# A two-layer graph network on one core: the rounds of both edge stages written out instead of looped

## The diff under test

`rounds` loses its loop and its last argument: every full round is called with an integer, so that every count, address and slice in it is a constant, on SyncE, TensorE, ScalarE and VectorE in both stages.

```diff
@@ -67,15 +67,11 @@
     return rnd, slot
 
 
-def rounds(eng, n_groups, body, drain, peel=1):
-
+def rounds(eng, n_groups, body, drain):
 
     full, rest = n_groups // U, n_groups % U
-    for rnd in range(min(peel, full)):
+    for rnd in range(full):
         body(rnd, range(U), 0)
-    if full > peel:
-        with eng.Fori(peel, full) as rnd:
-            body(rnd, range(U), 0)
     if rest:
         body(full, range(rest), 0)
     if drain:
@@ -1404,7 +1400,7 @@
...
-            rounds(sp, k.groups, body, 0, 4)
+            rounds(sp, k.groups, body, 0)
...
-            rounds(pe, k.groups, body, 3, 3)
+            rounds(pe, k.groups, body, 3)
...
-            rounds(act, k.groups, body, 2, 4)
+            rounds(act, k.groups, body, 2)
...
-            rounds(dve, k.groups, body, 3, 4)
+            rounds(dve, k.groups, body, 3)
...
-            rounds(sp, k.groups, body, 0, 4)
+            rounds(sp, k.groups, body, 0)
...
-            rounds(pe, k.groups, body, 4, 4)
+            rounds(pe, k.groups, body, 4)
...
-            rounds(act, k.groups, body, 5, 3)
+            rounds(act, k.groups, body, 5)
...
-            rounds(dve, k.groups, body, 5, 4)
+            rounds(dve, k.groups, body, 5)
```

## The program it belongs to

```python
# layer 0, h = relu(layernorm(x))
msg_in = concat([h[src], h[dst], edge_attr], -1)            # 200000 x 384
m = relu(msg_in @ msg_W1 + b1) @ msg_W2 + b2
agg = segment_sum(m, dst, N)
u = relu(concat([h, agg], -1) @ upd_W1 + ub1) @ upd_W2 + ub2
x = x + layer_norm(h + u) * gamma + beta
# layer 1, h = relu(layernorm(x)), with a self loop on each node
z = leaky_relu(x_l[src] + x_r[dst], 0.2)                     # heads x 32
e = einsum('ehc,hc->eh', z, att)
alpha = softmax of e over the edges of one dst
out = segment_sum(alpha * x_l[src], dst)
x = x + elu(out + bias)
```

## Baseline

| | before |
|---|---|
| time, median of 3 | 5387.18 us |
| profiled execution, its own time | 5359.59 us |
| profiled execution, span | 5357.7 us |
| instructions in the trace | 115591 |
| busy: TensorE / weight loads | 3637.7 us (68%) / 2569.8 us (48%) |
| busy: GpSimd / VectorE / ScalarE | 2988.5 us (56%) / 2065.3 us (39%) / 1796.1 us (34%) |
| granted TensorE clock, mean | 0.696 |
| instruction fetches (queues q8 and q14) | 32 and 60 packets, 0.52 and 0.49 MB |
| chain that ended last | TensorE 41%, "another core or an unknown queue" 23%, "issue" 21%, VectorE 7% |

### One profiled run, no edit

The page is one execution under the profiler, slowest core; times in us unless marked ns, Lnnn a source line. Parts: engine busy times, 40 slices in busy tenths (PEclk is TensorE's granted clock), DMA queues, the critical chain, the costliest instruction groups (busy, mean ns, idle before and its releaser), DMA issues.

```text
span 5357.7 us, 115591 instructions
## 1 busy us (share of the span) xinstructions
PE 3637.7 (68%) x30835; PEld 2569.8 (48%) x30835; DVE 2065.3 (39%) x7747; ACT 1796.1 (34%) x4374; POOL 2988.5 (56%) x3167
## 2 busy tenths in 40 slices
PE   4766666666666666666675777777767777777776
PEld 3655555555555555555553444444444444444444
DVE  3232333323323322322333444444444444444445
ACT  3222222222222222222223444444444444444444
POOL 5555555555555555555554555555555555556554
PEclk7666767667667666666667777777777666777677
DMA  5333333333333333333332222222222222222221
GB/s 141 110 103 98 101 103 100 104 95 102 100 99 102 100 97 100 100 97 101 104 93 61 68 68 67 67 67 66 67 67 67 67 67 67 68 67 68 67 67 49
DMA packets 397851, 456.11 MB, mean 85 GB/s; under 512 B 156421, under 2 KB 296931, under 8 KB 397759
## 3 DMA queue, kind: packets, MB, share of 16 engines
q1 hardware_dynamic: 297263, 249.90, 16.8%
q0 software_dynamic: 100096, 205.00, 15.2%
q10 hardware_dynamic: 400, 0.20, 0.0%
HBM read 434.70 MB, written 20.07 MB: 85 GB/s over the span
## 4 chain that ended last, share of the span: by engine, by line
PE 41%; another core or an unknown queue 23%; issue 21%; DVE 7%; DVEq 4%; ACT 3%; DMA 1%; ACTq 0%; POOL 0%; SPq 0%; POOLq 0%
PE bank L2186 8%; PE bank L1452 6%; PE bank L2179 4%; PE bank L2167 4%; PE bank L2196 3%; PE bank L2177 3%; PE bank L2199 3%; PE bank L1443 2%; PE bank L1454 2%; PE bank L1462 2%; DVEq L1549 2%; PE bank L1469 1%; ACT t_a_row L2235 1%; PE bank L1471 1%
## 5 line engine op out<-in xcount | busy, mean ns | idle before, releaser
L840 POOL DMA_INDIRECT m_ring<-tab_a,src_t x1564 | 1487.1, 951 | 1264.9 <-DVE m_pre L1545 831.2
L840 POOL DMA_INDIRECT t_ring<-tab_l,src_t x1564 | 1481.6, 947 | 1040.2 <-remote 594.9
L1452 PE MATMUL bank<-w,m_attr_t 128*128 128x128 f32 x3128 | 822.2, 395 | 86.4 <-ACT m_attr_t L1497 34.1
L1452 PEld LDWEIGHTS bank<-w,m_attr_t 128*128 128x128 f32 x3128 | 706.2, 278 | 160.8 <-issue 110.3
L2186 PE MATMUL bank<-t_zt,att_wn 128*128 128x512 f32 x782 | 654.8, 935 | 41.6 <-DVE t_zt L2295 41.6
L2223 ACT ACTIVATE t_a_edge<-bank 128x512 f32<-128x512 f32 x391 | 233.6, 597 | 1297.2 <-remote 1029.8
L1462 PE MATMUL bank<-m_hid,m_hot 128*32 128x129 f32 x3128 | 220.7, 365 | 641.9 <-DVE acc L1554 491.4
L2179 PE MATMUL bank<-ident,t_ring 128*128 128x128 f32 x1564 | 455.2, 352 | 256.1 <-issue 254.2
L2177 PE MATMUL bank<-t_hot_t,t_win 96*128 96x128 bf16 x1564 | 390.0, 259 | 301.1 <-issue 291.4
L1545 DVE TENSOR_TENSOR m_pre<-bank,m_ring 128x512 f32<-128x512 f32 x391 | 269.4, 689 | 665.5 <-PE bank L1454 345.7
L1502 ACT ACTIVATE m_hid<-m_pre 128x512 f32<-128x512 f32 x391 | 246.6, 631 | 762.0 <-DVE m_pre L1545 580.4
(11 more groups left out here) (253 smaller groups left out, 5773.0 us busy)
## 6 DMA issues: line engine op xcount, KB each, us to landing
m_ring<-in_edge_attr_dram SPq DMA_DIRECT2D x390, 256.0 KB
m_row<-dst_rows SPq DMA_DIRECT2D x391, 128.0 KB
t_row<-dst_rows SPq DMA_DIRECT2D x391, 128.0 KB
m_ring<-tab_a,src_t POOLq DMA_INDIRECT x1564
t_ring<-tab_l,src_t POOLq DMA_INDIRECT x1564
m_win<-tab_b SPq DMA_DIRECT2D x391, 24.0 KB
t_win<-tab_r SPq DMA_DIRECT2D x391, 24.0 KB
tab_b<-n_b SPq DMA_DIRECT2D x47, 96.0 KB
```

Of the source, the lines that this page charges most:

```text
L840: pool.indirect_dma_start(out=r.got[u][0:rows, j, :], out_offset=None, in_=table, in_offset=bass.IndirectOffsetOnAxis(ap=k.src_t[0:rows, g ...
L1452: pe.matmul(p_hid[q % 2][:, e], lhsT=attr_t[q % 2][:, e], rhs=k.w1[:, 2, :], start=True, stop=False)
```

## Timing with the edit

The edit saved 5.7% of the run time.

The kernel took 5077.73 us, median of 9 runs, against 5382.03 us before (10 runs): a ratio of 0.943, 95% interval 0.941 to 0.945, or 304 us less. One of the nine runs, of 7288 us, was disturbed and stands outside the comparison.

The account below looks back on a forecast made before the run. The prediction took the ring of semaphore waits between TensorE, ScalarE and VectorE to bound both edge stages. About 160 us from stage 1 and 0 to 10 from stage 2 gave 5387 - 165, about 5220 us, between 5030 and 5420.

Parts of the forecast that it names:

- the rate of early written-out rounds: First three or four rounds per stage, already straight-line before: stage 1 6.5 us a group against 7.1 looped, stage 2 both 6.25.
- a ring of waits: Both edge stages: semaphore waits between TensorE, ScalarE and VectorE set the time of a group of 512 edges; no engine full.
- Stage 1 gains 0.45 us a group, 160 us: Stage 1: about 0.45 us of the early-to-looped difference counted, times 352 looped groups, about 160 us saved.
- missing tile work and a ring filled ahead: Stage 1's early rounds: part of node-tile work missing and gathers filled ahead, so only about 0.45 us of the difference counted.
- Stage 2 gains 0 to 10 us: Stage 2: straight-line and looped rounds both ran at 6.25 us a group, so 0 to 10 us gain taken.
- Each wait's overhead, with its gate increment: Both stages: loop and every register-valued wait, with the gate increment following each, removed from 44 to 45 rounds per stage.
- Fetching straight-line code is light: Instruction queues: several hundred packets needed in all, a price the early rounds carry already.
- The forecast slower way: Late code fetches stop engines: 0.3 us more per group over 352 groups of one stage, about 5490 us; chance of slower 0.16.

## Afterwards

### Why the prediction was right in direction and too small

The main cause: stage 1 is paced by GpSimd's indirect gathers, which come in bursts, and by the stop between two bursts; with the rounds written out these stops became fewer (187 against 237) and shorter (2.72 us against 3.35), and GpSimd's idle time ahead of stage 1's gathers fell from 1264.9 to 987.9 us. These 277 us are stage 1's whole gain, and stage 1 is all but 3 of the 281 us between the profiled spans (304 us between the medians). That the gathers pace the stage was shown on the written-out kernel: with three of four left out it took 3955.39 us in place of about 5080. With TensorE and SyncE alone looped again in stage 1, two thirds of the gain went.

The number landed in its range for a reason that didn't depend on the mechanism: the forecast compared the rate of early written-out rounds with that of the loop. The mechanism that it named, a ring of waits, is not what paces the stage once it is written out; as far as the forecast leaned on that, its direction was luck.

- *Stage 1 gains 0.45 us a group, 160 us.* Right in kind, too small in size; this is the term that was off. The stage went from 2719.9 to 2442.4 us, 277 us, or 0.79 us for each of the 352 looped groups. The forecast took 6.5 us a group from the early rounds (23 groups in 150 us) and then allowed something back for missing tile work and a ring filled ahead. Neither allowance was due: with full tile work the written-out rounds run at 6.3 us (79 groups in 500 us). The stretch was also not what it was taken for, and too short. TensorE writes out three rounds only, so that its last 50 us, with 7 groups, were already in TensorE's loop (which alone costs nothing, as a later run showed). And the 16 groups before these took 6.6 us each from start to start in the kernel before, but between 6.2 and 6.6 in eight other kernels of this case whose code is the same up to there: so few groups can't settle a few tenths of a us.
- *Stage 2 gains 0 to 10 us.* Right: 5.8 us of 2480, in one profiled execution each, too little to tell from nothing. Why stage 2 gains nothing was not tested. There a gather slot is freed by TensorE's matmul and not by VectorE's sum, which may be the reason.
- *The ring of waits between TensorE, ScalarE and VectorE sets the time, as no engine is full.* Wrong for the written-out kernel: with three of four gathers of stage 1 left out and every wait kept, a group took 3.4 us instead of 6.3. The looped kernel was not run with fewer gathers, so what its ring would take by itself is open. That the waits cost only what they add to the stop between the bursts is argued from these rows, not shown.
- *Each wait's overhead, with its gate increment, can be saved.* Shown for the increment, with the separate wait instruction that it forces: with constant counts but the increments kept in both stages, the ratio to the kernel before was 0.9715 against 0.943, so that half the gain was lost.
- *Fetching straight-line code is light.* Right: in stage 1 the two instruction queues moved 179 packets between 300 and 2500 us, 2.2 MB, at 0.4% of the DMA engines' time, with no sign of a price in the steady rate. The forecast slower way, fetches that come late, did not happen.

Which engine's waits matter: no single one explains it. Looped again in stage 1 with all else written out, VectorE alone gave back 1.0 of the 5.7 points (per cent of the time before) that the change had gained, TensorE nothing, ScalarE with SyncE nothing to speak of, TensorE with ScalarE nothing; TensorE with SyncE gave back two thirds (ratio 0.981). TensorE with VectorE gave back 1.5 points. TensorE's and SyncE's signals meet in one place: SyncE waits for TensorE's matmuls before each load, TensorE for SyncE's loads. But the loads are issued some 40 us ahead, so late data are unlikely. Where that pair is looped, as in the kernel before, TensorE runs out of work towards the end of a burst and waits for VectorE's accumulation (378.5 and 441.1 us between 300 and 2600 us, against 84.0 in the full change); with TensorE and ScalarE looped it doesn't (36.7). Why that pair together costs 38 parts in 1000 and neither alone any is not settled; nor is by what means the gathers hold up TensorE's signals. That SyncE alone costs nothing is taken from the run with ScalarE and SyncE looped.

### What to carry to other kernels

An engine with a low busy share can still pace a stage: GpSimd was 56% busy. That its idle time falls by what the stage gains proves nothing, since this is so for every engine whose work stays the same; leave part of its work out and see whether the stage follows (here 3.4 us a group instead of 6.3). When early written-out rounds already show a rate, check from which round on each engine is still written out, read it over more than some 20 groups, and don't discount it without a row. When undoing a change engine by engine, try pairs too: single undos here added up to about 1 of the 5.7 points, one pair alone to nearly 4.

### What the runs showed of the hardware

- During a burst of gathers TensorE's signals come late, and the engines that wait for them stand. While the last four gathers of a burst of eight were issued in stage 1 of the full change, VectorE was 6 to 10% busy, ScalarE 6 to 18% and TensorE 67 to 88%. In one such burst TensorE's last matmul of a group is recorded as ending at 1505.62 us, and the sum on VectorE that needs it starts at 1511.43, when the burst has landed; an event of the semaphore waited for stands at 1511.41. Within 0.3 us of it (1511.41 to 1511.69) stand five signals of TensorE whose matmuls are recorded as ending between 1505.62 and 1509.92, which speaks for late signals and not late work, though TensorE's ends are modelled. With three of four gathers left out, the same signal stood 0.01 us behind the recorded end (median). The Trainium skill, "Perfetto Trace Analysis", says that the profiler's end of a TensorE instruction is an estimate and that its signal comes once PSUM has acknowledged the data; the size of this lag, 5.8 us, is from this trace alone.
- The granted TensorE clock was higher where TensorE was busier: 0.92 at 94% busy with three of four gathers of stage 1 left out, 0.68 at 74% in the full change, both from 500 to 1000 us. These are means over two levels, 0.5 (1.2 GHz) and 1.0 (2.4 GHz).
- Writing out all 48 rounds of both stages on four engines raised the instruction fetches from 1.0 to 6.3 MB over the whole kernel, with no sign of a cost: the steady part of stage 1 took 6.3 us a group.
